# Band transfers moved to ScalarE's queue, one tile of the normalisation moved to GpSimd, and VectorE's small steps put ahead of its large one

## The diff under test

Band transfers of every chunk after the first group's go from GpSimd's queue to ScalarE's, beside the rest and bias transfers that are there already, and use their semaphore. ScalarE normalises five tiles and GpSimd four. At step 6 VectorE's low half comes after the statistics and the spread of the sums, and at step 7 after the reciprocal and the scale. In most chunks ScalarE's copy for the rest columns comes ahead of its high half. The 30 filler matmuls before the first group's shared sums are gone.

```diff
-    NT_ACT = 6
+    NT_ACT = 5
...
-    N_AWAKE_SHARE = 30
...
         def load_band(eng, g, k):
 
+            landed = band_loaded[k] if g else taps_loaded[k]
+
             for r0 in range(0, IR, BAND_ROWS):
                 r1 = r0 + BAND_ROWS
-                load_rows(eng, g, k, r0, r1, max(0, IR - TAPS + 1 - r1), min(ROWS, IR - r0), taps_loaded[k])
+                load_rows(eng, g, k, r0, r1, max(0, IR - TAPS + 1 - r1), min(ROWS, IR - r0), landed)
...
# GpSimd, steps
-                    if i % CHUNK == 0 and i and not last_group(g):
-                        pool.wait_ge(half_done[0], g * CG + i)
-                        load_band(pool, g + 1, i // CHUNK - 1)
-                    if i == CG - 1 and not last_group(g):
-                        pool.wait_ge(half_done[0], (g + 1) * CG)
-                        load_band(pool, g + 1, NCH - 1)
...
# ScalarE, load_rest_and_bias
                 act.wait_ge(half_done[0], (g - 1) * CG + (k + 1) * CHUNK)
+                load_band(act, g, k)
                 load_rest(act, g, k)
                 load_bias(act, g, k)
...
# ScalarE, before the steps
-            normalise(0, 3)
             act.wait_ge(chan_ready, 1)
             take_second_half(0, 0)
+            normalise(0, 3)
             high(0, 2)
...
# ScalarE, steps
+                    g2, i2, there = later(g, i, 4)
+                    if there and i2 % CHUNK == 0 and i2:
+                        rest_copy(g2, i2 // CHUNK)
                     g2, i2, there = later(g, i, 3)
                     if there:
                         high(g2, i2)
                     g2, i2, there = later(g, i, 4)
-                    if there and i2 % CHUNK == 0:
-                        rest_copy(g2, i2 // CHUNK)
+                    if there and i2 == 0:
+                        rest_copy(g2, 0)
...
# VectorE, steps
-                    g2, i2, there = later(g, i, 2)
-                    if there:
-                        low(g2, i2)
                     if i == SCALE_AT and not last_group(g):
                         reciprocal(g + 1)
                         scale_and_shift(g + 1)
+                    g2, i2, there = later(g, i, 2)
+                    if there and (i != TRIPLE_AT or last_group(g)):
+                        low(g2, i2)
...
                     if i == TRIPLE_AT and not last_group(g):
                         aggregate(g + 1, NCH - 1)
                         spread_triples(g + 1)
+                        low(g, i + 2)
...
# TensorE
-                        pe.wait_ge(band_loaded[i // CHUNK], (g + 1) * N_BAND * 16)
-                        pe.wait_ge(taps_loaded[i // CHUNK], (g + 1) * N_TAPS * 16)
+                        pe.wait_ge(band_loaded[i // CHUNK], (N_BAND + g * (N_TAPS + N_BAND)) * 16)
+                        if g == 0:
+                            pe.wait_ge(taps_loaded[i // CHUNK], N_TAPS * 16)
                     convolve(g, i)
                     if i == SCALE_AT and not last_group(g):
-                        if g == 0:
-                            stay_awake_for_share()
-                        share_triples(g + 1, g == 0)
+                        share_triples(g + 1, False)
```

More of the change, by code:

```diff
@@ L1075, in stay_awake @@
                     nc.tensor.matmul(cps[:, 1, 0:P], ident16[:, :], ident16[:, :], start=True, stop=True)
[L1077 to L1081, removed]
             def shift_halos(j):
```

## The computation

```python
# x: (32, 384, 56, 56) float32
g = x.reshape(32, 32, 12, 56, 56)                     # 32 groups of 12 channels
v = ((g - mean(g)) / sqrt(var(g) + 1e-5)).reshape(x.shape)   # over the last three axes
out = (dwconv(v, w77, 3, 3) + dwconv(v, w53, 2, 1) + dwconv(v, w35, 1, 2)
       + dwconv(dwconv(v, w7w, 0, 3), w7h, 3, 0)
       + dwconv(dwconv(v, w5w, 0, 2), w5h, 2, 0) + b77 + b53 + b35)   # depthwise
return x + out
```

## Baseline

| what | value |
|---|---|
| time, median of two runs | 188.35 us (187.9 to 188.8) |
| the profiled execution: its time, its span | 190.09 us, 188.1 us |
| cores in it | 184.4 to 188.1 us |
| busy: PE, DVE, ACT, POOL | 164.5, 150.3, 146.5, 150.8 us |
| ScalarE's normalisation, 6 tiles (L692) | 48 of 996 ns |
| ScalarE's high half (L700), second half (L722) | 47 of 1238 ns, 47 of 668 ns |
| GpSimd's normalisation, 3 tiles (L554) | 48 of 639 ns |
| GpSimd's sum (L620) | 47 of 1135 ns |
| GpSimd issuing a band transfer (L369) | 24 of 580 ns |
| VectorE's low half (L893), statistics (L839) | 47 of 1347 ns, 63 of 611 ns |

### Profiler output for the unedited kernel

One profiled execution on the slowest core, in us unless ns is written; L12 is line 12 of the kernel. 1 busy time (PEld: TensorE's weight loads), 2 busy tenths in 40 slices (PEclk: granted clock), 3 DMA queues, 4 the chain that ended last, 5 costly groups with the idle time before them and its releaser, 6 DMA issues.

```text
span 188.1 us, 5142 instructions; the slowest of 8 cores (184.4 to 188.1 us)
## 1 busy us (share of the span) xinstructions
PE 164.5 (87%) x1970; PEld 155.1 (82%) x1970; DVE 150.3 (80%) x263; ACT 146.5 (78%) x188; POOL 150.8 (80%) x208
## 2 busy tenths in 40 slices
PE   0097979879899999999999999987899999999990
PEld 0042769869899899999998999976899999999980
DVE  5787756899996999999889979939896757566570
ACT  6830289799996799989987989994859999998710
POOL 7899848867999899997968998947679999885340
PEclk9999999999999999999999999999999999999997
DMA  4999999999999999989999999999709257170664
GB/s 126 245 303 336 279 216 306 361 296 308 315 308 284 305 298 197 307 235 286 360 177 235 304 328 267 279 403 337 267 39 352 66 137 282 64 283 3 244 266 176
DMA packets 16780, 47.87 MB, mean 254 GB/s; under 512 B 2462, under 2 KB 3915, under 8 KB 16756
## 3 DMA queue, kind: packets, MB, share of 16 engines
q1 hardware_dynamic: 14097, 43.12, 68.9%
q0 software_dynamic: 1152, 2.77, 10.5%
q10 hardware_dynamic: 1507, 1.64, 2.9%
HBM read 28.05 MB, written 19.47 MB: 253 GB/s over the span
## 4 chain that ended last, share of the span: by engine, by line
DMA 39%; PE 29%; SPq 10%; POOL 8%; DVE 6%; issue 4%; ACT 1%; POOLq 0%; DVEq 0%; ACTq 0%
DMA out_dram<-xin 22%; DMA xin<-in_x_dram 17%; PE cps L1045 11%; PE tps L1012 7%; PE cps L1056 5%; SPq L411 4%; SPq L395 4%; SPq L416 3%; POOL xin L620 2%; POOL z L554 2%; DVE bns L839 2%; DVE xL L893 2%; PE tps L1089 2%; PE cps L1075 1%; POOL xin L537 1%
## 5 line engine op out<-in xcount | busy, mean ns | idle before, releaser
L1045 PE MATMUL cps<-band,xT 122*128 122x168 f16 (+1 forms) x864 | 76.3, 232 | 2.7 <-DVE xin L901 1.8
L700 ACT ACTIVATE xT<-tps 120x1280 f16<-120x1280 f32 x47 | 58.2, 1238 | 12.0 <-PE tps L1009 11.8
L1045 PEld LDWEIGHTS cps<-band,xT 122*128 122x128 f16 x864 | 62.4, 97 | 3.9 <-DVE xin L901 2.4
L620 POOL TENSOR_TENSOR xin<-xin,y 128x490 f32<-128x490 f32 x47 | 53.4, 1135 | 14.3 <-DVE xin L901 13.8
L893 DVE TENSOR_TENSOR xL<-tps,xT 120x1152 f16<-120x1152 f32 x47 | 63.3, 1347 | 1.9 <-ACT xT L700 1.8
L1012 PE MATMUL tps<-ident,z 128*120 128x128 f32 x432 | 55.0, 273 | 2.4 <-ACT z L692 1.3
L692 ACT ACTIVATE z<-xin,norm 128x720 f32<-128x720 f32 x48 | 47.7, 996 | 3.8 <-DVE norm L887 3.7
L1012 PEld LDWEIGHTS tps<-ident,z 128*120 128x120 f32 x432 | 46.9, 138 | 3.5 <-issue 3.5
L1056 PE MATMUL cps<-band,xL 122*128 122x168 f16 (+1 forms) x432 | 45.9, 232 | 0.0
L839 DVE BATCH_NORM_STATS2 bns<-xin 128x6 f32<-128x448 f32 x63 | 36.1, 611 | 3.9 <-DMA xin<-in_x_dram 3.9
L901 DVE SCALAR_TENSOR_TENSOR xin<-cps,chan,xin 128x378 f32<-128x378 f32 (+1 forms) x44 | 26.5, 602 | 15.7 <-PE cps L1056 15.6
(11 more groups left out here) (93 smaller groups left out, 109.5 us busy)
## 6 DMA issues: line engine op xcount, KB each, us to landing
out_dram<-xin SPq DMA_DIRECT2D x47, 392.0 KB, 13.9
xin<-in_x_dram SPq DMA_DIRECT2D x18, 560.0 KB, 16.5
xin<-in_x_dram SPq DMA_DIRECT2D x18, 476.0 KB, 16.6
xin<-in_x_dram SPq DMA_DIRECT2D x12, 392.0 KB, 9.1
band<-taps_strip POOLq DMA_DIRECT2D x24, 112.5 KB, 8.0
rband<-rest_strip ACTq DMA_DIRECT2D x9, 105.0 KB
out_dram<-xin ACTq DMA_DIRECT2D x1, 392.0 KB, 3.9
rband<-rest_strip SPq DMA_DIRECT2D x3, 105.0 KB
```

Of the source, the lines that this page charges most:

```text
L620: nc.gpsimd.tensor_tensor(xs, xs, y[:, i % 2, :].rearrange("p (r w) -> p r w", w=WIDTHS[1]), ALU.add).then_inc(sum_done, 1)
L700: nc.scalar.activation(xT[0:KP, i % 3, :], tps[0:KP, i % 2, 0:(NT + 1) * P], ACT.Copy).then_inc(hi_ready, 1)
L1045: nc.tensor.matmul(dst[:, :, col:col + cols], xT[0:KB, i % 3, t * P:(t + 1) * P], mats[part][:, :, off:off + cols], start=(t, part) == (sp ...
```

## Expected

TensorE was taken as the bound, at 3.00 us per channel, with only its pauses to win. Minus 2 (late load), 1.5 (waits) and 0.5 (fillers), plus 1 (low half): minus 3 us, 185.4 us, range 182 to 188.8.

## Timing with the edit

Change in run time: +2.2%.

The changed kernel takes 193.27 us (191.71 to 208.93, median of 11 runs) beside 188.95 us for the kernel before in the same session: a ratio of 1.0225, 95% interval 1.018 to 1.0269, so it is slower, by about 2%. (The ratios here leave out disturbed runs, as the one of 208.93 us, in which four cores were granted a clock of 0.84 to 0.85; the medians in microseconds do not.) The profiled execution has cores of 188.3 to 191.1 us, against 184.4 to 188.1 us before.

What follows compares the result with a forecast made beforehand.

Steps and rivals of the forecast that it cites:

- what ScalarE pays for issuing: Issuing per chunk: GpSimd was to lose 1.16 us of it; the sum held no issuing cost for ScalarE.
- The late load of x: VectorE's 2.83 us wait near 126 us, costing 2.5 us: most was expected to go, minus 2 us.
- some 8 us of DMA time: DMA engines, full until about 130 us: about 4% of 188 us may come free, some 5 us before the late load.
- the prediction's rate for ScalarE's queue: DMA share per byte, from 2.9% for 1.64 MB: all 24 band transfers would take 4.9% instead of 10.5%.
- The late low half: VectorE's 1.35 us low half, later at two steps of three groups: TensorE may wait 0.2 us each, plus 1 us.
- a slower end: Steps 6 and 7: six TensorE stalls of 1.35 us, 8.1 in all, gains near 4; over 2% slower had chance 0.07.
- TensorE's waits for GpSimd's rest columns and for the first normalised tile of a group: Waits of 2.0 and 1.3 us: the earlier copy and earlier scale should cut them by about 1.5 us.
- The removed filler matmuls: Fillers before the first group's shared sums: removal worth perhaps 0.5 us.
- ScalarE's tile: Normalisation per channel: ScalarE loses 0.17 us (996 ns for six tiles), GpSimd gains some 0.2 us (639 ns for three).

## Afterwards

### Why the prediction was wrong

**The main cause.** The kernel became slower, by a ratio of 1.0225 (1.018 to 1.0269), because ScalarE now issues the four transfers of a chunk in one lump and starts none of the instructions that stand behind them until the last is issued (0.10 or 0.11 us after it, in all nine chunks of the slowest core). Two band transfers take 759 ns each to issue, the rest transfer 599 and the bias 358 (medians), about 2.5 us in all; on the slowest core a lump took 2.54 to 3.87 us. ScalarE's read of the convolution's second half out of PSUM (`y`) stands behind it, and TensorE, which needs that PSUM half, waited 4.4 to 7.8 us per core in 9 or 10 places, against 0.7 or 0.8 before. With the band transfers put back on GpSimd and all else of the change kept, those waits were 1.5 to 2.1 us and the ratio to the kernel before 0.9934; with nothing but the band transfers moved, 4.3 to 7.7 us and 1.0135; with the same transfers on the same queue but in two lots two steps apart, 0.5 to 0.6 us and 0.9941.

**The step that failed: what ScalarE pays for issuing.** The prediction's sum counted 1.16 us of issuing per chunk as taken off GpSimd, and put nothing against it on ScalarE, which issues those transfers now. The profile before had the price's shape: of the rest and bias transfers that ScalarE issued already, one took 0.32 us and the other 0.52 (medians), and they lay under the instruction ahead, so that `y` followed without a wait, as here:

```profile
66.70 0.32 ACTq L387 DMA_DIRECT2D rband<-rest_strip  x1
66.83 1.23 ACT L700 ACTIVATE xT<-tps 120x1280 f16<-120x1280 f32 x1
67.05 0.44 ACTq L381 DMA_DIRECT2D band<-bias_strip  x1
67.94 0.68 ACT L722 ACTIVATE y<-cps,chan 128x490 f32<-128x490 f32 x1
```

Four, at about 2.5 us, do not fit under it. The Trainium skill, "DMA: Bandwidth & Descriptors", section "Issuing engines are not separate DMA queues", calls the time to initiate a DMA usually small beside the DMA itself. For one transfer the trace agrees: GpSimd's band transfers in the changed kernel took 0.56 us to issue and landed after 8.7 (medians). But it was the issues' sum on a busy engine that set the time.

**The late load of x: wrong as a gain.** In the profile before, VectorE stood 2.83 us near 126 us for a load of x that came late, and the prediction took 2 us as won there, since cheaper transfers would free some 8 us of DMA time. The share of GpSimd's and ScalarE's queues did fall, from 10.5 + 2.9 = 13.4% to 8.6 + 2.0 = 10.6%, but of spans of 188.1 and 191.1 us that is 4.9 us, not 8: the prediction's rate for ScalarE's queue gives 3.7% for the 2.08 MB that came to it, and they took about 5.7%. And the load was not made punctual: with the band transfers on ScalarE's queue in two lots, VectorE stood over 1 us for such loads on six of eight cores, up to 4.8 us, against three cores and up to 4.7 before. In the changed kernel itself one profile has 0.2 us at most and the other 4.6. What makes the load late was not tried.

**The late low half: right in kind, a little small.** At two steps of each of three groups VectorE now takes the low half of a channel after its small steps, and the prediction put 1 us of waiting on it. TensorE's waits for the low half rose from 1.0 to 2.4 us, and fell to 0.3 to 0.7 us when VectorE's old order was put back in the changed kernel; that took 0.5 us off the median core of a run. The prediction also named a slower end, 192.5 us, if each of the six steps stalled TensorE by 1.35 us. That did not come: the longest single wait was 0.9 us. That the time ended near 192.5 us is chance, as its cause is another.

**The other terms.** TensorE's waits for GpSimd's rest columns and for the first normalised tile of a group were to fall by 1.5 us: 2.0 fell to 1.1, and 1.3 stayed, so 0.9. The removed filler matmuls were worth more than the 0.5 us assumed: they filled 1.74 us, and in the changed kernel the transposes begin 0.02 us after the convolution ends. ScalarE's tile saved 106 ns (996 to 890) and not 170, and cost GpSimd 105 ns (639 to 744) and not 200. Without the late load's 2 us these terms and the low half were to give 1.0 us in sum; with the band transfers on GpSimd the rest of the change takes 0.9934 of the kernel before (0.989 to 0.9978), 1.2 us of 188.95. The sum came near although single terms missed in both directions, which is luck.

### What to carry to other kernels

A DMA issued from ScalarE took its place among ScalarE's instructions here: add up the issue times of all transfers that stand together and hold them against the instruction they can lie under and the slack behind it. If the sum is longer, spread them over steps before moving them to another queue; here that alone took the waits for `y` from 4.4 to 7.8 us down to 0.6, while those for the normalised tiles rose from 1.3 us to at most 3.6. And a wait that shrinks in the new profile is no gain until it is seen to shrink in a kernel that is not slower for another reason, and in more than one execution.

### What the runs showed of the hardware that was not expected

The issue time of the rest transfer went with what was issued just before it. It took 323 ns in the median before, 599 ns right behind two band transfers in the changed kernel, and 328 ns again when issued two steps later. The band transfers themselves, 112.5 KB against the 105 KB of a rest transfer, took over twice the 323 ns to issue, with a spread that reached 1683 ns (an instruction's duration min, median, max in the changed kernel):

```profile
L367 ACTq DMA_DIRECT2D band<-taps_strip x18: 730/759/1683, 51.6 to 160.0; - x18
...
L367 POOL DMA_DIRECT2D band<-taps_strip x6: 547/556/797, 16.9 to 34.5; - x6
```

```profile
L387 ACTq DMA_DIRECT2D rband<-rest_strip x9: 504/599/861, 53.3 to 160.8; - x9
```

So ScalarE's hardware queue was no quicker to issue a band transfer (759 ns) than GpSimd's software queue (556 ns). What lengthens an issue was not tried.

The instruction ahead of an issue ran on beside it: in the changed kernel the first 1.24 us of a lump that began at 65.62 us lay under ScalarE's copy that began at the same time. Those behind it waited.

A pause of TensorE can cost more than its length: with the band transfers and VectorE's order both put back, one core stood 2.38 us for the late load, was then granted half the clock for some 3 us, and took 2.15 us for nine transposes instead of 1.15. The kernel before had a pause of 1.83 us at the late load and kept its clock at 1.00.
